# Three projections for sixteen heads, and another order of the banded layers, in an eight-core kernel

## The chip, the cores and the metric

The kernel runs on 8 cores of one Trainium2 chip. Each core has five engines with their own instruction streams: TensorE (PE; its weight loads are listed apart as PEld), VectorE (DVE), ScalarE (ACT), GpSimd (POOL) and SyncE (SP), which here only issues DMAs. Engines meet through semaphores. All cores run the same program, each on one of eight sequences, and they exchange nothing. The metric is the device time in microseconds (us) of the slowest core.

## The reference

The input x is 8 sequences of 512 rows with 128 features, in float32. Four residual blocks follow one another, each `x = x + layernorm(block(layernorm(x)))`:

- a gated attention with batch statistics over all eight sequences, which is why each core reads all of x;
- a mixture of 16 experts with a shared part;
- the **heads**: a mix of two attentions of 16 heads of 8 features, `out = alpha * softmax(q k^T / s) v + (1 - alpha) * softmax(q kp^T / s) v` with the same q and v and two key projections, then an output projection;
- the **banded layers**: two layers, each with an attention of 8 heads of 64 features and a feed-forward part.

The banded layer, cut to what matters:

```python
h = shift_token(x)                      # the upper 64 features come from the row before
q, k, v = split(h @ wqkv)               # 3 x 512 columns
q, k = l2norm(q) * qs, l2norm(k) * ks
q, k = rotary_xpos(q, k)                # rotation with a scale by position
sim = 8 * q k^T, masked to the own and the preceding window of 64 rows
x = x + softmax(sim) v @ wo
h = layernorm(shift_token(x)) @ w1 + b1
a, g = split(h)                         # 341 columns each
x = x + (a * gelu(g)) @ w2 + b2
```

## The kernel before, in words

Rows lie in four tiles of 128; most operations work on a 128x512 block of float32, one bank of the matmul results' memory (`ps`, eight banks).

**Heads.** Four heads make a group (G = 4), and a group has two steps, one for k and one for kp: STEPS = 8. A step has STEP = 8 bodies on PE, counted through all steps by k. In body k PE issues two score matmuls for the maxima (`scores_for_maxima`, L1351), two for the exponentials of an earlier step (`scores_for_exps`, L1377), a half of the weighting by v (`weigh`, L1389), and once a step the turn of the maxima (`turn_maxima`, from L1355: its first matmul is L1358), which subtracts the row maxima from q. DVE reduces each score bank to a maximum (`maxima`, L982), ACT takes the exponentials (L649). Three score banks go round, so PE waits for DVE at each.

So that the scores keep float32's precision with the faster fp32r matmul, each number is split into a rounded part and a remainder, and q and k are laid out in 32 rows for each head: three terms for each feature and a few rows of ones. Before the change the layout came from the weights: POOL builds `waug`, in which the weights of a group's four heads stand three times over, and one projection for each group and kind (`project_heads`, L1339, two float32 passes) gives the layout at once. ACT rounds it (`rounded`, L632), and DVE puts the remainder in the proper rows (`parts`, L971). That is 12 projections, two ahead of the loop and ten in it, at the bodies that `PROJECT_IN` names (2, 4, 11, 18, 20, 27, 34, 36, 43, 50). q and both k are kept for two groups (`q_max`, `kk`), so the operations of a later group wait for the reads of an earlier one. The values' projection (L1404) stands ahead of the loop.

**Banded layers.** All engines walk the same timetable of slots; every action of a tile stands at a slot of its own, relative to the tile's first (a tile starts every TILE = 4 slots), and what an engine issues within a slot has a fixed order. The slots are constants: `PROJECT` (the projections of q, k, v, L1464), `TURN` (the transposes of the rotated k and q, `turn_q_or_k`, L1474), 0 (`local_scores`: two matmuls that write the masks, L1484, and 32 of scores, L1493), `PROBS` (`turn_probs`, L1505, two halves), `WEIGH` (`local_weigh`, L1519), `OUTPUT` (`output_rows`, L1533). On DVE are the rotation (L1084 to L1093), the norms' sums (L1069), the scaling by them (L1101), the maxima of the scores (L1114, and the product L1117), the sums of the exponentials (L1123) with the reciprocals (L1125), and the output's addition (`output_added`, L1150). ACT has the squares and copies, the exponentials (L741) and `heads_out` (L748). POOL has the inverse norms (L531), the sum of the two rotated parts of q (`q_rows`, L540) and the product with the reciprocals (L545).

The feed-forward part works on halves of two tiles: `shift_upper` (L1541 to L1546) at `HALF_START`, statistics and normed rows on DVE (L1021 to L1035), then `turn_half` and `ff_up` / `ff_down` (L1559, L1568) from `HALF_FF`. The next layer starts `LAYER_SLOTS` after the one before; its first columns are turned at `-LEAD`, those of its second half at `LATE`.

A `stir` (L1215) is a matmul of constants whose result nobody reads.

## Time and profile before

| | |
|---|---|
| median of 3 runs | 375.24 us (374.83 to 375.45) |
| the profiled execution | 377.3 us |
| its span on the slowest core (core 7) | 374.7 us; the other seven 369.5 to 372.4 |
| PE busy | 313.9 us, 84% of the span |
| DVE, ACT, POOL busy | 237.5 (63%), 182.3 (49%), 91.1 (24%) |
| mean granted clock of PE, core 7 | 0.940; the others 0.949 to 0.957 |

The profile's page is taken on core 7, and all rows below are of it. Busy shares are averages over the span: the first 80 us are the first two blocks, 80 to 214 the heads, 222 to the end the banded layers. Times in rows are microseconds from the start of the span. A busy PE includes its stirs. The profiled execution took 2.6 us more than its span, and it was 2.06 us above the median.

### The profile page before, as it was taken

The page shows a single profiled execution, that of the slowest core. Times are in us where ns is not written, and L with a number is a line of the kernel's source. Part 1 is how long each engine was busy: PE and PEld are TensorE (multiplying, and loading weights), DVE is VectorE, ACT ScalarE, POOL GpSimd, SP SyncE. Part 2 cuts the span into 40 slices and gives each one's busy share as a digit, 9 for nine tenths or more (in the row PEclk, how much of TensorE's full clock was granted, in tenths as well). Part 3 has the DMA queues.
Part 4 walks back from the last instruction along what each step waited for, and adds up shares of the span by engine and source line. Part 5 has one row for each costly group of instructions (what it writes and reads, how often), then busy time and mean ns, then how long its engine had stood idle before and what let it go on. Part 6 is the DMA issues. An engine that isn't in the chain of part 4 may idle for free.

```text
span 374.7 us, 6044 instructions; the slowest of 8 cores (369.5 to 374.7 us)
## 1 busy us (share of the span) xinstructions
PE 313.9 (84%) x2232; PEld 171.4 (46%) x2232; DVE 237.5 (63%) x636; ACT 182.3 (49%) x363; POOL 91.1 (24%) x104
## 2 busy tenths in 40 slices
PE   0798999989999999999999889776768976776973
PEld 0574445534434433434443434444647533455742
DVE  2922752478887887888860168888443885765334
ACT  1543042111377777778777314545563563666201
POOL 1622254080000000000000024555420466272010
PEclk9999989989999999999999999899689996998867
DMA  7995000000000000000000001110000111000000
GB/s 163 274 301 206 0 1 3 1 0 2 0 0 2 3 0 2 0 3 0 2 2 0 3 0 28 30 30 16 2 0 2 28 28 31 14 2 3 0 15 14
DMA packets 5645, 11.30 MB, mean 30 GB/s; under 512 B 1472, under 2 KB 2880, under 8 KB 5488
## 3 DMA queue, kind: packets, MB, share of 16 engines
q1 hardware_dynamic: 5184, 10.35, 9.7%
q10 hardware_dynamic: 432, 0.57, 0.6%
q8 instruction: 17, 0.28, 0.3%
q14 instruction: 12, 0.10, 0.1%
HBM read 8.82 MB, written 0.26 MB: 24 GB/s over the span
## 4 chain that ended last, share of the span: by engine, by line
PE 58%; DVE 13%; ACT 10%; issue 10%; DVEq 4%; POOLq 2%; POOL 2%; DMA 1%; ACTq 0%
PE ps L1389 9%; PE ps L1351 7%; PE ps L1215 6%; PE ps L1377 4%; ACT l_p L741 4%; PE ps L1339 4%; PE ps L1464 3%; PE ps L1559 3%; PE ps L1533 3%; PE ps L1299 3%; PE ps L1312 3%; PE ps L1505 2%; PE ps L1493 2%; POOLq L462 2%; PE ps L1398 1%
## 5 line engine op out<-in xcount | busy, mean ns | idle before, releaser
L982 DVE TENSOR_REDUCE mx<-ps 128x1 fp32r<-128x512 f32 x128 | 81.0, 684 | 15.4 <-PE ps L1351 15.2
L649 ACT ACTIVATE arena<-ps 128x512 f32<-128x512 f32 x128 | 69.7, 597 | 17.1 <-PE ps L1377 15.2
L1215 PE MATMUL ps<-calm 128*128 128x512 bf16 x210 | 57.3, 395 | 0.7 <-DVE ln_ve L806 0.7
L499 POOL TENSOR_TENSOR ln_rs<-ln_ve,small 128x2 f32<-128x2 f32 (+1 forms) x10 | 8.3, 825 | 193.8 <-DVE ln_ve L806 148.0
L1389 PE MATMUL ps<-arena,v_aug 128*32 128x256 f32 x512 | 40.3, 390 | 2.9 <-ACT oT L670 2.9
L741 ACT ACTIVATE l_p<-ps,l_nb,l_sc 128x128 f32<-128x128 f32 x64 | 23.4, 468 | 25.3 <-DVE l_nb L1117 25.2
L1351 PE MATMUL ps<-kk,q_max 32*128 32x512 f32 x128 | 34.6, 494 | 0.3 <-DVE mx L982 0.2
L1215 PEld LDWEIGHTS ps<-calm 128*128 128x128 bf16 x210 | 18.6, 101 | 28.2 <-issue 12.0
L531 POOL TENSOR_TENSOR rn<-ssq,small 128x8 f32<-128x8 f32 x16 | 26.0, 1640 | 20.7 <-DVE ssq L1072 20.7
L1464 PE MATMUL ps<-wqkv_sb,hT 128*128 128x512 f32 x48 | 26.9, 648 | 3.2 <-ACT hT L681 1.8
L1377 PE MATMUL ps<-q_exp,kk 32*128 32x512 f32 x128 | 28.0, 407 | 0.0
L1351 PEld LDWEIGHTS ps<-kk,q_max 32*128 32x128 f32 x128 | 13.6, 181 | 27.5 <-DVE mx L982 21.8
L1505 PE MATMUL ps<-mats,l_p 128*128 128x128 f32 x64 | 12.3, 326 | 14.7 <-POOL l_p L545 9.1
L545 POOL TENSOR_TENSOR l_p<-l_p,l_rec 128x512 f32<-128x512 f32 x16 | 16.7, 1042 | 28.0 <-DVE l_rec L1125 27.9
L1389 PEld LDWEIGHTS ps<-arena,v_aug 128*32 128x32 f32 x512 | 10.5, 108 | 25.0 <-issue 13.2
L1474 PE MATMUL ps<-mats,arena 128*128 128x128 f32 x64 | 10.6, 290 | 8.9 <-DVE arena L1101 8.0
L1505 PEld LDWEIGHTS ps<-mats,l_p 128*128 128x128 f32 x64 | 8.8, 167 | 17.5 <-POOL l_p L545 13.6
L1377 PEld LDWEIGHTS ps<-q_exp,kk 32*128 32x128 f32 x128 | 14.6, 183 | 3.3 <-ACT arena L649 2.6
L955 DVE TENSOR_TENSOR hid<-ps,act_h 128x512 f32<-128x512 f32 x10 | 6.9, 690 | 13.9 <-ACT act_h L621 13.9
L1114 DVE TENSOR_REDUCE l_mx<-ps 128x4 f32<-128x512 f32 x16 | 11.0, 685 | 7.4 <-PE ps L1493 7.4
L731 ACT COPY arena<-ps 128x512 f32<-128x512 f32 x16 | 9.6, 599 | 12.4 <-PE ps L1505 12.4
L1474 PEld LDWEIGHTS ps<-mats,arena 128*128 128x128 f32 x64 | 7.6, 146 | 16.7 <-DVE arena L1101 11.6
(234 smaller groups left out, 537.3 us busy)
## 6 DMA issues: line engine op xcount, KB each, us to landing
arena<-x SPq DMA_DIRECT2D x4, 448.0 KB, 10.1
arena<-arena SPq DMA_DIRECT2D x14, 128.0 KB, 2.3
wqkv_sb<-wqkv SPq DMA_DIRECT2D x1, 1536.0 KB, 14.8
fw_sb<-fw SPq DMA_DIRECT2D x1, 682.0 KB, 14.0
wa_sb<-ew_a SPq DMA_DIRECT2D x1, 640.0 KB, 10.5
wd_sb<-ew_d SPq DMA_DIRECT2D x1, 640.0 KB, 13.0
arena<-c_rot SPq DMA_DIRECT2D x1, 512.0 KB, 11.8
wo_sb<-wo SPq DMA_DIRECT2D x1, 512.0 KB, 15.4
```

The source lines that it names most:

```text
L531: pool.tensor_tensor(rn[:, t, c, :], ssq[:, c, :], half_neg[:, 0:LH], ALU.pow)\
L545: pool.tensor_tensor(l_p[:, e:LH:2, :], l_p[:, e:LH:2, :], l_rec[:, e:LH:2].unsqueeze(2).to_broadcast([P, PAIRS, P]), ALU.mult)\
L649: act.activation(prob[:, w % 3, 2 * jp + i, :], ps[:, exp_bank(m), :], ACT.Exp, scale=HD ** -0.5).then_inc(s_exp, 1)
L741: last = act.activation(l_p[:, h, :], ps[:, 3 + e, a * P:(a + 1) * P], ACT.Exp, bias=l_nb[:, h:h + 1], scale=l_sc[:, t % 2, h:h + 1])
L982: dve.tensor_reduce(mx[:, s % 2, qt, c:c + 1], ps[:, 3 + n % 3, :], AX.X, ALU.max, negate=True).then_inc(s_amax, 1)
L1215: pe.matmul(ps[:, bank, :], calm[:, 0:P], calm[:, :], start=True, stop=True)
L1351: pe.matmul(ps[:, 3 + n % 3, :], q_max[r, g % 2, qt * P:(qt + 1) * P], kk[r, g % 2, a, :], start=True, stop=True).then_inc(s_aps, 1)
L1377: pe.matmul(ps[:, exp_bank(m), :], kk[r, g % 2, a, kt * P:(kt + 1) * P], q_exp[r, a, :], start=True, stop=True).then_inc(s_sps, 1)
L1389: last = pe.matmul(ps[32 * j:32 * j + 32, 6, half], v_aug[:, kt, 4 * (s // 2) + j, :], prob[:, w % 3, j, half], start=(kt == 0 and h == 0) ...
L1464: pe.matmul(ps[:, c, :], hT[:, t * P:(t + 1) * P], wqkv_sb[:, l, c, :], start=True, stop=True).then_inc(l_qkv, 1)
L1474: last = pe.transpose(ps[:, 6 - c, a * P:(a + 1) * P], qk_rows[:, c, a * P:(a + 1) * P], ident)
L1505: last = pe.transpose(ps[:, 5 + e, a * P:(a + 1) * P], l_p[:, 2 * a + e, :], ident)
```

## The change

Two parts of the kernel change in one version.

In the heads there are three projections, one for each kind (k, q, kp), with the plain weights of all 16 heads. ACT copies a projection rounded (`near`), DVE takes the remainder (`left`). Group 0's k and q are put in the layout by PE, two matmuls each with constant matrices `place`, and copied by ACT. All others (kp of group 0, all of groups 1 to 3) are put there by DMA from `near` and `left`, three transfers of 64 KB for each group and kind, 30 in all, issued by SP. The rows of ones are filled in ahead by POOL. `q_max` and `kk` hold all four groups. The projection of kp and that of the values go into the first two bodies.

In the banded layers the slots move: PROJECT one later, OUTPUT one earlier, the halves of the feed-forward two earlier, LATE three later, LAYER_SLOTS from 28 to 23. Within a slot, the transposes of k go behind the projections on PE, and `heads_out` goes between the two halves of the exponentials on ACT. Output rows always use bank 7. Stirs are added before the waits of `turn_probs` and after `local_weigh`, after the transposes of k, at the shifts, before the last chunk of `ff_up`, and, in the rest of the kernel, before each transpose of `turn_rows`.

```diff
-        PROJECT = -2 * TILE
-        TURN = PROJECT + 5
+        PROJECT = 1 - 2 * TILE
+        TURN = PROJECT + 4
-        OUTPUT = TILE + 2
-        HALF_START = (2 * TILE + 3, 4 * TILE + 3)
+        OUTPUT = TILE + 1
+        HALF_START = (2 * TILE + 1, 4 * TILE + 1)
         HALF_FF = (HALF_START[0] + 2, HALF_START[1] + 2)
-        LEAD, LATE = 1 - PROJECT, -3
+        LEAD, LATE = 1 - PROJECT, 0
-        LAYER_SLOTS = 28
+        LAYER_SLOTS = 23
...
+            def spread(g, kind):
+                dst = q_max[:, g, :] if kind == 0 else kk[:, g, kind - 1, :]
+                for r in range(3):
+                    src = (near, left)[TERMS[kind][r]]
+                    sp.dma_start(dst[r:P:4, :].bitcast(F32), src[32 * g:32 * g + 32, kind, :].bitcast(F32))\
+                        .then_inc(s_spread[g][kind], 16)
+            sp.wait_ge(s_ones, 1)
+            sp.wait_ge(s_near, 3)
+            sp.wait_ge(s_left, 3)
+            spread(0, 2)
+            for g in range(1, G):
+                for kind in KINDS:
+                    spread(g, kind)
...
-            for i in range(2):
-                rounded(i)
+            def placed(i):
+                act.wait_ge(s_placed, i + 1)
+                dst = (kk[:, 0, 0, :], q_max[:, 0, :])[i]
+                act.activation(dst, ps[:, (2, 6)[i], :], ACT.Identity, bias=(k_ones[:, 0:1], 0.0)[i]).then_inc(s_first, 1)
+            rounded(KINDS[0])
+            rounded(KINDS[1])
+            act.wait_ge(s_ones, 1)
+            placed(0)
+            placed(1)
+            rounded(KINDS[2])
...
-                t = tile_in(n, OUTPUT - 1)
-                if t is not None:
-                    heads_out(l, t)
...
                     exps(l, t, 0)
+                t = tile_in(n, WEIGH)
+                if t is not None:
+                    heads_out(l, t)
+                t = tile_in(n, 0)
+                if t is not None:
                     exps(l, t, 1)
...
-            def parts(i):
+            def remainder(kind):
+                dve.wait_ge(s_near, KINDS.index(kind) + 1)
+                dve.tensor_tensor(left[:, kind, :], ps[:, KIND_BANK[kind], :], near[:, kind, :].bitcast(F32), ALU.subtract)\
+                    .then_inc(s_left, 1)
...
                 for t in range(T):
+                    if idle is not None:
+                        stir(idle, 1)
                     if rows:
                         pe.wait_ge(rows, count + (t + 1))
...
-            def project_heads(i):
-                g, kind = i // 3, KINDS[i % 3]
-                pe.matmul(ps[:, proj_bank(i), :], waug[:, kind, g, :, :, :].rearrange("p j r d -> p (j r d)"),
-                          xT[:, :], start=True, stop=True).then_inc(s_proj, 1)
+            def project_heads(kind):
+                pe.matmul(ps[:, KIND_BANK[kind], :], w1_sb[:, kind, :], xT[:, :], start=True, stop=True).then_inc(s_proj, 1)
...
+            def place_first(i):
+                kind, bank = KINDS[i], (2, 6)[i]
+                pe.wait_ge(s_near, i + 1)
+                pe.matmul(ps[:, bank, :], place[:, 2 * i, :], near[:, kind, :], start=True, stop=False)
+                pe.wait_ge(s_left, i + 1)
+                pe.matmul(ps[:, bank, :], place[:, 2 * i + 1, :], left[:, kind, :], start=False, stop=True)\
+                    .then_inc(s_placed, 1)
+            project_heads(KINDS[0])
+            project_heads(KINDS[1])
+            stir(6, 1)
+            place_first(0)
             stir(6, 2)
+            place_first(1)
+            stir(7, 3)
...
+                if k == 0:
+                    project_heads(KINDS[2])
+                if k == 1:
+                    project_values()
...
-                if k in PROJECT_IN:
-                    pe.wait_ge(*free)
-                    project_heads(PROJECT_IN[k])
-                    free = (s_part, PROJECT_IN[k] + 1)
...
             def turn_probs(l, t, e):
-                pe.wait_ge(l_pn, half_no(l, t, e))
                 if t + 1 < T:
                     pe.wait_ge((l_kT, l_qT)[e], l * T + t + 2)
+                stir(5 + e, 1)
+                pe.wait_ge(l_pn, half_no(l, t, e))
...
                 last.then_inc(l_pv, 1)
+                stir(5, 1)
...
-                t = tile_in(n, TURN)
-                if t is not None:
-                    turn_q_or_k(l, t, 1)
...
+                t = tile_in(n, TURN)
+                if t is not None:
+                    turn_q_or_k(l, t, 1)
+                    stir(6, 1)
                 if n in HALF_START:
                     shift_upper(l, HALF_START.index(n))
+                    stir(sum_bank[HALF_START.index(n)], 2)
...
-                    if m == (2, 3)[h]:
+                    if m == 2:
+                        stir(sum_bank[h], 2)
                         ff_up(l, h, 2)
```

## Rows read from the trace of the kernel before

**Rows 1.** The page: the chain that ended last by engine, and the granted clock in 40 slices.
```profile
PE 58%; DVE 13%; ACT 10%; issue 10%; DVEq 4%; POOLq 2%; POOL 2%; DMA 1%; ACTq 0%
...
PEclk9999989989999999999999999899689996998867
```
**Rows 2.** Timeline (start, length, engine, line, form, count, idle before): the turns of maxima.
```profile
99.76 0.58 PE L1358 MATMUL ps<-q_max,ident_r 128*128 128x512 f32 x1
...
182.16 0.58 PE L1358 MATMUL ps<-q_max,ident_r 128*128 128x512 f32 x1
...
194.24 0.58 PE L1358 MATMUL ps<-q_max,ident_r 128*128 128x512 f32 x1
```
**Rows 3.** Timeline: a projection within a step, and the maxima behind it.
```profile
144.16 1.13 PE L1339 MATMUL ps<-xT,waug 128*128 128x512 f32 x2
...
145.75 1.29 DVE L982 TENSOR_REDUCE mx<-ps 128x1 fp32r<-128x512 f32 x2 [1.04 <-PE ps L1351]
```
**Rows 4.** Timeline: the start of the heads, and the end of the first step.
```profile
81.25 3.31 PE L1339 MATMUL ps<-xT,waug 128*128 128x512 f32 x4
...
86.56 1.29 DVE L982 TENSOR_REDUCE mx<-ps 128x1 fp32r<-128x512 f32 x2 [0.59 <-PE ps L1351]
...
96.51 3.73 DVE L982 TENSOR_REDUCE mx<-ps 128x1 fp32r<-128x512 f32 x6
```
**Rows 5.** An issue on SP's queue in the timeline, and the page's part on DMA issues.
```profile
227.71 0.51 SPq L441 DMA_DIRECT2D arena<-arena  x1
...
arena<-arena SPq DMA_DIRECT2D x14, 128.0 KB, 2.3
```
**Rows 6.** Timeline: first and last tile's masks of both layers, and the last instruction.
```profile
235.57 0.59 PE L1484 MATMUL ps<-band,ident_bf 128*128 128x512 bf16 x2
...
269.80 1.06 PE L1484 MATMUL ps<-band,ident_bf 128*128 128x512 bf16 x2
...
303.40 0.59 PE L1484 MATMUL ps<-band,ident_bf 128*128 128x512 bf16 x2
...
337.39 0.59 PE L1484 MATMUL ps<-band,ident_bf 128*128 128x512 bf16 x2
...
371.96 0.42 DVE L1145 TENSOR_TENSOR xa<-xa,xn 128x256 f32<-128x256 f32 x1
```
**Rows 7.** Timeline: tile 2 of layer 0, from masks to the sums.
```profile
258.90 0.59 PE L1484 MATMUL ps<-band,ident_bf 128*128 128x512 bf16 x2
...
259.30 0.69 DVE L1084 TENSOR_TENSOR wa_sb<-ps,rot 128x512 f32<-128x512 f32 x1
...
260.64 0.68 DVE L1114 TENSOR_REDUCE l_mx<-ps 128x4 f32<-128x512 f32 x1
...
261.60 2.91 ACT L741 ACTIVATE l_p<-ps,l_nb,l_sc 128x128 f32<-128x128 f32 x8 [1.91 <-DVE l_nb L1117]
...
263.14 0.69 DVE L1123 TENSOR_REDUCE l_sum<-l_p 128x4 f32<-128x512 f32 x1
```
**Rows 8.** Windows (length, busy and count by engine, granted clock, DMA): after tile 0's scores.
```profile
237.60:241.00 3.40, 1.19 (x7) 0.54 (x6) 3.25 (x6) 2.66 (x8) 2.19 (x2) 0.99 0.01 1
241.00:244.40 3.40, 3.40 (x12) 2.03 (x10) 2.64 (x7) 2.98 (x7) 1.04 (x1) 0.50 0.00 0
```
**Rows 9.** Timeline: the tail of layer 1.
```profile
344.00 1.11 PE L1505 MATMUL ps<-mats,l_p 128*128 128x128 f32 x4 [1.83 <-POOL l_p L545]
...
350.23 0.60 PE L1505 MATMUL ps<-mats,l_p 128*128 128x128 f32 x4
...
357.72 0.28 DVE L1150 TENSOR_TENSOR o_rows<-o_rows,ps 128x128 f32<-128x128 f32 x1
...
358.05 0.79 PE L1541 MATMUL ps<-o_rows,mats 128*128 128x128 f32 x2 [2.55 <-DVE o_rows L1150]
```
**Rows 10.** Timeline: a product on POOL and a small one on DVE.
```profile
238.52 1.26 POOL L540 TENSOR_TENSOR arena<-wa_sb 128x512 f32<-128x512 f32 x1
...
238.85 0.96 DVE L1117 TENSOR_TENSOR l_nb<-l_mx,l_sc 128x4 f32<-128x4 f32 x1
```

More of the change, by code:

```diff
@@ L116, in build @@
         one = small[:, 17:18]
-        q_low, k_low, kp_low, k_one, kp_one = (small[:, 32 + i:33 + i] for i in range(5))
+        k_ones = small[:, 32:34]
         rot_in = part(3 * 4 * N + 384, 4, T, LD)
@@ L268, in build @@
         s_proj = signal("s_proj")
-        s_rnd = signal("s_rnd")
-        s_part = signal("s_part")
+        s_ones = signal("s_ones")
+        s_near = signal("s_near")
+        s_placed = signal("s_placed")
+        s_first = signal("s_first")
+        s_left = signal("s_left")
+        s_spread = [[signal(f"s_spread{g}{kind}") for kind in range(3)] for g in range(G)]
         s_aps = signal("s_aps")
@@ L624, in _, with rounded @@
             columns(1, xT[:, :])
-            def rounded(i):
-                act.wait_ge(s_proj, i + 1)
-                if i >= 2:
-                    act.wait_ge(s_part, i - 1)
-                act.activation(rnd[:, i % 2, :], ps[:, proj_bank(i), :], ACT.Identity,
-                               bias=(0.0, k_one, kp_one)[KINDS[i % 3]]).then_inc(s_rnd, 1)
+            def rounded(kind):
+                act.wait_ge(s_proj, KINDS.index(kind) + 1)
+                act.copy(near[:, kind, :], ps[:, KIND_BANK[kind], :]).then_inc(s_near, 1)
             def shifts(s):
@@ L1000, in _ @@
             dve.wait_ge(c_heads, 1)
-            for i in range(2):
-                parts(i)
+            remainder(KINDS[0])
+            remainder(KINDS[1])
             for k in range(BODIES):
                 s, r = k // STEP - 1, k % STEP
+                if k == 1:
+                    remainder(KINDS[2])
                 if k < EXPS:
@@ L1202, in _, with turn @@
         def _(pe):
-            def turn(src, dst, rows=None, count=0):
+            def turn(src, dst, rows=None, count=0, idle=None):
                 for t in range(T):
+                    if idle is not None:
+                        stir(idle, 1)
                     if rows:
@@ L1274, in turn_rows @@
             def turn_rows(k, src):
-                turn(src, ps[:, 0, :], s_rows, tiles_before(k)).then_inc(s_turned, 1)
+                turn(src, ps[:, 0, :], s_rows, tiles_before(k), idle=5).then_inc(s_turned, 1)
             stir(0, 10)
@@ L1330, in _ @@
             turn_rows(1, xn)
-            stir(5, 2)
+            stir(5, 3)
             pe.wait_ge(s_cols, 1)
@@ L1714 @@
     }
-    for name, a in zip(("c_mat", "c_sel", "c_band", "c_small", "c_rot"), constants()):
+    for name, a in zip(("c_mat", "c_sel", "c_band", "c_small", "c_rot", "c_place"), constants()):
         arrays[name] = a
```

118 lines of the change are left out of this document (54 added, 64 removed).

## Prediction

> **What bounds the kernel now.** I read the chain of waits first [rows 1]: TensorE (PE) holds 58% of it, VectorE (DVE) 13% and ScalarE (ACT) 10%, and no engine beside PE has a stretch to itself. But the granted-clock line beneath shows that the span is not one stage: nearly full speed up to about slice 22 and dips to 6 and 7 in the last third, in the banded layers. So the two halves of the change have to be read in their own stages, and the averages decide nothing.
>
> *Heads.* The second view is the timeline of the matmul that opens each turn of the maxima, once in each of the eight steps [rows 2]: 99.76, then 182.16, last 194.24. Seven steps take 94.48 us. The last has no projection and takes 12.08; the other six hold eight projections (the ones done at k = 11 to 50). A step is paced by an alternation of PE and DVE: DVE takes 16 maxima, PE feeds it two matmuls at a time, ACT takes the exponentials beside it. A projection breaks this: its two passes hold PE for 1.13 us, and the next pair of maxima on DVE waits 1.04 us for PE [rows 3].
>
> *Banded layers.* The third view is the time of the masks' matmul, the first of a tile's scores [rows 6]: 235.57 to 269.80 for tiles 0 to 3 of layer 0, 303.40 to 337.39 for layer 1; the last add ends at 372.38. Within a tile the third view's engines hand over to each other [rows 7]: scores to the maxima on DVE (260.64), 2.91 us of exponentials on ACT, sums on DVE (263.14), and so on through POOL and back to PE. This is a latency chain in which PE is idle for much of the time, and idling is followed by half clock: PE is busy 1.19 of 3.40 us at 0.99, and the next 3.40 us are granted 0.50, the 1.2 GHz level [rows 8].
>
> **The change part by part.** The sum is made in the profiled run: it took 377.3 us, 2.6 more than its span of 374.7, and 2.06 more than the median of 375.24. I take 2.06 off at the end.
>
> *A. Eight projections leave the steps.* All seven steps should then last what the step without a projection lasts: 7 x 12.08 = 84.6 against 94.48, −9.9 us. Check: (94.48 − 84.6) / 8 = 1.24 a projection, and the rows show 1.13 held by PE and 1.04 of idle DVE, with some more behind it on DVE, where the parts' operation stands among the maxima. Bounds: eight times 1.04 less a step's own jitter, about −7, and, if the last step is itself longer than it needs be (16 maxima at 0.635 and a change of step of 1.2 make 11.4), −13.
>
> *B. The first eight bodies.* The third projection sat in them. First maximum at 86.56, the last six begin at 96.51 and take 3.73 [rows 4], so 13.7 us for sixteen; at 3.73/6 = 0.62 each the sixteen take 10.0, plus the remainder of the third kind on DVE (about 0.7, as a 128x512 operation of DVE with two inputs) and one wait for PE behind the third projection and the values (0.4 to 1.0): 11.5 to 11.8. −2.0 (0 to −3.5).
>
> *C. The start.* Before: two projections, 3.31 us at half clock, then the rounded copy, parts and the first maximum 5.31 us after 81.25 [rows 4]. After: projection (1.13), near copy (0.6), remainder (0.7), two placing matmuls (0.3 to 0.6 each), copy with the bias (0.65), for k and then for q half a step behind; the value projection and the table load have gone behind. At full clock that is again 5.2 us. It costs 0, between −1.3 (full clock, overlapped better) and +1.5 (half clock for all five matmuls).
>
> *The placed copies by DMA.* Thirty transfers of 64 KB are issued by SP, which has nothing else at that time. A comparable issue takes 0.51 us on its queue and a 128 KB transfer from the on-chip memory into itself lands after 2.3 us [rows 5]. Thirty issues at 0.56 us apart are 17 us, so the first kind (three transfers) is there some 4.5 us after the remainder, and is needed one step (11 us) later; group 1 is complete after twelve transfers, 9 us, and needed two steps later. Cover of 2.5 us and more: 0. Should the cover go (transfers one after another, 30 x 2.3 = 69 us), group 1 comes at 28 us, 5 to 8 us late; this is a rival below. In POOL's queue the constants' copies replace the building of the weights, while it idles: 0.
>
> The Trainium skill speaks against many small transfers ("DMA: Bandwidth & Descriptors", Rules for kernel authors): under 64 KB one pays mostly overhead. No run here shows 64 KB transfers between two places of the on-chip memory. By that rule the transfers are still overlapped, and the sum stands.
>
> *D. Stirs among the transposes of rows.* Four dummy matmuls before the transposes at the end of the heads lie on the path; the masks' pair, of a stir's shape, takes 0.59 [rows 6], so 0.3 each, some of it under a row's wait: +0.8 (0 to 1.7, which is four at about half clock).
>
> Heads: −9.9 − 2.0 + 0 + 0.8 = −11.1 (−9 to −13.5).
>
> *E. The banded layers.* I walked the new order with the old durations. Steady tile, 1 to 2: scores read at +1.74 (masks 0.59, 1.10 of scores), two maxima 1.70, the q rotation 1.3 that now stands between maxima and sums, sums and reciprocals 0.95, POOL's norm 1.04, the sum of q's parts now behind it 1.26, and then transposes, projection and stirs, 2.7 to 3.1: 11.1, against 10.90 to 12 now.
> Tile 0 to 1 gains a wait: the second half's columns (LATE 0) stand on ACT behind both exponentials, so the projection of k for tile 2 starts at 1.74 + 0.96 + 2.91 + 0.75 = 6.4 after the masks, and all PE work behind it is in order, 5.5 us: 11.9 in layer 0; in layer 1, where DVE has the sums of tile 1 first, 13.1.
> Tile 2 to 3: the statistics of half 0 (1.2 us) now stand on DVE ahead of the second reciprocal; the norm and the transposes follow: 12.7 against 10.90 [rows 6].
> Three tiles: 11.9 + 11.1 + 12.7 = 35.7 against 34.23 in layer 0, +1.5; 36.9 against 33.99 in layer 1, +2.9 [rows 6].
> From tile 3 to the next layer's masks: 33.9 against 33.60, +0.3: the projection of k comes 5 us earlier, but the reciprocal of tile 3 is 3.4 us later, with the hidden rows ahead of it on DVE.
> The tail, from the masks at 337.39 to the end, 35.0 us: today the first half's feed-forward stands between the two halves of tile 3's turned probabilities (344.00 and 350.23), and the last output add waits on DVE behind the finished rows (357.72, so that the second half starts at 358.05) [rows 9]. That wait of 6.2 us and one of 2.2 go; 4.4 of it comes back, since the feed-forward comes before tile 3's probabilities in DVE's queue: 31.0, −4.0.
> Warm sum: 1.5 + 2.9 + 0.3 − 4.0 = +0.7.
> Then the clock. In the new wait of tiles 0 to 1 PE is idle 4.4 and 5.6 us, and [rows 8] shows what follows: 3.40 us at 0.50, a loss of about 1.7 us each. The stirs are laid at such waits but are short; no row shows how much they hold. I charge half of 2 x 1.7: +1.7. E = +2.4, between −5 (the stirs also spare one or two of the existing half-clock stretches) and +11.
>
> Row for row there is one more thing. The maxima's small product takes 0.96 us under POOL's 1.26 us operation [rows 10], where the same form elsewhere takes 0.16. The new order puts the scaling of k, with two inputs from the on-chip memory, beside POOL's norm: up to +0.7 in each of eight tiles, or 0 where it doesn't meet; I leave it in the range. The Trainium skill ("SBUF — State Buffer", Who interferes with whom) says that such a pair shares a port, held for a whole instruction; by that rule and these rows the sum would be up to +5. The trace agrees with 0.96 against 0.16.
>
> Total −11.1 + 2.4 = −8.7: profiled run 368.6, median 366.5 us.
>
> **The rivals.**
> *The stirs hold the clock.* For: half-clock stretches now follow idle ones [rows 8], and stirs stand at most waits; sparing two stretches of 6.8 us saves 2 x 3. Against: most stirs last 0.3 us in a wait of 2 to 5. E = +0.7 − 6 = −5.3 gives 358.8; one stretch, 362.
> *The banded layers eat it (other side).* The new waits (columns behind both exponentials, half 0 on DVE ahead of the reciprocal) leave PE idle in both layers, each followed by half clock, and POOL meets DVE in each tile: 0.7 + 3.4 + 5.6 + another 2 from two more stretches = +11.7 gives 375.9. It decides once the banded loss is over 11.1. For: DVE is late to the reciprocal at tile 3 in my walk. Against: it needs every one of them.
> *Parts late.* Transfers not overlapped: −8.7 + 7 = −1.7, 373.6. Against: an issue each 0.56 us [rows 5].
> *The steps don't shrink to 12.08,* because DVE and ACT fill a step by themselves: −5 in A, 371.4. Against: the last step [rows 2].
>
> **How the numbers follow.** Forecast, 363 to 371: 0.54. Stirs hold the clock, 358.5 to 363: 0.22. Steps don't shrink, 370 to 373: 0.07. Parts late, 372 to 376: 0.06, half of it still faster. Other side: 0.11, of which 0.02 ends at no change. The measurement can tell 0.2%, 0.75 us. Faster 0.54 + 0.22 + 0.07 + 0.03 = 0.86; same 0.03; slower 0.11. The range 359.5 to 374 leaves out the far stirs' side and the other side, some 0.2.
>
> **What would show it.** Steps right: distances of 12.1 between the turns of the maxima, no wait of DVE over 0.6 in them. B: sixteen maxima in under 12 us. Parts: the waits at the first scores of each group. E: tile distances of 12, 11 and 12.7, tail of 31; half clock behind tile 0's scores. I would be wrong in the heads if a step still takes 13, and in the banded layers if tiles are under 11 or the clock stays full there.

## The result: the heads gain, the banded layers lose more

The changed kernel takes 377.78 us (median of 4, 377.38 to 378.15), the kernel before 375.03 beside it: a ratio of 1.0072 (95% interval 1.0055 to 1.0090), slower by 0.7%, where 366.5 was forecast. The profiled run took 377.61 us with a span of 376.1 on core 7.

The page after, its chain by engine and its granted clock, to be laid beside [rows 1]:

```profile
PEclk9999999999999999999999998898999888978897
...
PE 53%; DVE 12%; ACT 11%; issue 10%; POOL 6%; DVEq 4%; POOLq 2%; DMA 1%; ACTq 0%
```

PE has lost 5 points of the chain and POOL won 4: more of the chain that ended last runs through POOL. The turns of the maxima in the timeline, the first and the last of the eight and one between, answer to [rows 2]:

```profile
98.80 0.58 PE L1379 MATMUL ps<-q_max,ident_r 128*128 128x512 f32 x1
...
172.10 0.58 PE L1379 MATMUL ps<-q_max,ident_r 128*128 128x512 f32 x1
...
184.19 0.58 PE L1379 MATMUL ps<-q_max,ident_r 128*128 128x512 f32 x1
```

The last comes at 184.19, not 194.24: the heads are 10.05 us ahead. The masks of the tiles and the end, which answer to [rows 6]:

```profile
226.68 0.59 PE L1522 MATMUL ps<-band,ident_bf 128*128 128x512 bf16 x2
...
265.78 0.59 PE L1522 MATMUL ps<-band,ident_bf 128*128 128x512 bf16 x2
...
301.44 0.60 PE L1522 MATMUL ps<-band,ident_bf 128*128 128x512 bf16 x2
...
341.79 0.59 PE L1522 MATMUL ps<-band,ident_bf 128*128 128x512 bf16 x2
...
373.03 0.43 DVE L1161 TENSOR_TENSOR xa<-xa,xn 128x256 f32<-128x256 f32 x1
```

The first masks come 8.89 us earlier than before, the end 1.08 later. From the masks to the end it is 373.46 − 226.68 = 146.78 against 136.81: the banded layers lost 9.97. The other cores tell the same, only more so: 145.7 to 146.7 on cores 0 to 6, while before they have 134.0 to 134.6 on all but core 7, which was the laggard then. On the mean of the eight cores the first masks come 8.3 us earlier, and the banded layers take 146.4 us against 134.7, 11.7 more.

### The profile page after: what moved, and what is told of

It reads as the page before. It is cut to its first block, busy times and chain, and to the rows that moved or that the text cites. A ratio compares the mean times of both kernels' runs of the same rounds, so it can differ in the third digit from the quotient of the medians.

```text
span 376.1 us, 6112 instructions; the slowest of 8 cores (373.8 to 376.1 us)
## 1 busy us (share of the span) xinstructions
PE 311.7 (83%) x2277; PEld 172.1 (46%) x2277; DVE 233.1 (62%) x627; ACT 178.3 (47%) x357; POOL 95.3 (25%) x98
## 3 DMA queue, kind: packets, MB, share of 16 engines
q1 hardware_dynamic: 6624, 12.58, 11.7%
## 4 chain that ended last, share of the span: by engine, by line
PE 53%; DVE 12%; ACT 11%; issue 10%; POOL 6%; DVEq 4%; POOLq 2%; DMA 1%; ACTq 0%
PE ps L1410 9%; PE ps L1233 8%; PE ps L1372 7%; PE ps L1398 4%; PE ps L1502 4%; ACT l_p L761 4%; PE ps L1317 3%; POOL rn L544 3%; PE ps L1512 2%; PE ps L1330 2%; POOLq L475 2%; PE ps L1544 2%; PE ps L1531 1%; PE ps L1419 1%; ACT arena L659 1%
## 5 line engine op out<-in xcount | busy, mean ns | idle before, releaser
L998 DVE TENSOR_REDUCE mx<-ps 128x1 fp32r<-128x512 f32 x128 | 80.7, 686 | 12.0 <-PE ps L1372 11.7
L1233 PE MATMUL ps<-calm 128*128 128x512 bf16 x269 | 77.4, 392 | 0.7 <-DVE ln_ve L828 0.7
L512 POOL TENSOR_TENSOR ln_rs<-ln_ve,small 128x2 f32<-128x2 f32 (+1 forms) x10 | 8.3, 825 | 168.2 <-DVE ln_ve L828 136.3
L1502 PE MATMUL ps<-wqkv_sb,hT 128*128 128x512 f32 x48 | 29.2, 704 | 12.7 <-ACT hT L701 11.8
L1233 PEld LDWEIGHTS ps<-calm 128*128 128x128 bf16 x269 | 24.8, 102 | 31.1 <-issue 10.0
L1372 PE MATMUL ps<-kk,q_max 32*128 32x512 f32 x128 | 33.2, 494 | 0.0
L1512 PE MATMUL ps<-mats,arena 128*128 128x128 f32 x64 | 13.1, 341 | 6.9 <-DVE arena L1117 5.5
L1502 PEld LDWEIGHTS ps<-wqkv_sb,hT 128*128 128x128 f32 x48 | 9.3, 219 | 16.8 <-ACT hT L701 12.7
L1512 PEld LDWEIGHTS ps<-mats,arena 128*128 128x128 f32 x64 | 9.8, 179 | 15.6 <-DVE arena L1117 9.3
L1062 DVE SCALAR_TENSOR_TENSOR hid<-ps,fb_sb,act_h 128x256 f32<-128x256 f32 (+1 forms) x12 | 5.6, 481 | 18.0 <-ACT act_h L716 17.6
L738 ACT COPY kT<-ps 128x512 f32<-128x512 f32 x8 | 4.7, 587 | 24.9 <-PE ps L1512 24.9
L1595 PE MATMUL ps<-xT,fw_sb 128*128 128x256 f32 (+1 forms) x48 | 12.6, 401 | 4.5 <-DVE hid L1062 4.3
## 6 DMA issues: line engine op xcount, KB each, us to landing
arena<-c_rot SPq DMA_DIRECT2D x1, 512.0 KB, 11.9
```

What stands on the lines that cost most here:

```text
L998: dve.tensor_reduce(mx[:, s % 2, qt, c:c + 1], ps[:, 3 + n % 3, :], AX.X, ALU.max, negate=True).then_inc(s_amax, 1)
L1233: pe.matmul(ps[:, bank, :], calm[:, 0:P], calm[:, :], start=True, stop=True)
L1372: pe.matmul(ps[:, 3 + n % 3, :], q_max[r, g, qt * P:(qt + 1) * P], kk[r, g, a, :], start=True, stop=True).then_inc(s_aps, 1)
L1502: pe.matmul(ps[:, c, :], hT[:, t * P:(t + 1) * P], wqkv_sb[:, l, c, :], start=True, stop=True).then_inc(l_qkv, 1)
L1512: last = pe.transpose(ps[:, 6 - c, a * P:(a + 1) * P], qk_rows[:, c, a * P:(a + 1) * P], ident)
L1595: last = pe.matmul(ps[0:m, up_bank[h] + c % 2, H2 * a:H2 * a + H2], fw1_sb[:, l, w:w + m], xT[:, H2 * h:H2 * h + H2], start=True, stop=True)
```

## The experiments

All 18 runs below were on chips that held the clock down through the heads on most cores, where the kernel before takes 389 to 391 us; each ratio is to it on the same chip. The windows view (length, busy time and count of PE, PEld, DVE, ACT, POOL, granted clock, DMA) of 50 us within the heads, first of the changed kernel in the first comparison, then of the heads' part alone (h1 below) on such a chip:

```profile
110.00:160.00 50.00, 47.95 (x439) 22.02 (x432) 43.51 (x76) 39.30 (x74) 0.00 (x0) 1.00 0.01 1
```
```profile
110.00:160.00 50.00, 48.85 (x378) 19.76 (x374) 40.19 (x66) 35.47 (x66) 0.00 (x0) 0.81 0.05 13
```

1.00 against 0.81, and 439 against 378 matmuls in the same 50 us: a step of the heads takes 13.80 there and 12.32 at full clock. The old heads slow down as much: in b1, b2 and b3 below, which have them, the seven steps take 103.0 us on such cores against 94.5 in the first comparison, and the new ones 93.6 against 85.4. So the steps gain 9.4 us there, and 9.1 at full clock. What is smaller there is the gain at the start: the new heads' first maximum comes at 91.95 and the old ones' at 90.74 (means of 80 and of 24 cores), where at full clock both come at about the same time. On core 2 of h1 the 0.81 ends at 182 us, ahead of the banded layers. These are compared by the distances between the tiles' masks. This table has them, worked out from the timelines (each on the slowest core of the profiled run):

| kernel | ratio to before | layer 0: tiles 0-1, 1-2, 2-3 | to layer 1 | layer 1: 0-1, 1-2, 2-3 | tail | masks to end |
|---|---|---|---|---|---|---|
| before (core 7) | | 11.80 11.53 10.90 | 33.60 | 12.83 12.06 9.10 | 34.99 | 136.8 |
| changed | 1.0072 | 14.19 11.10 13.81 | 35.66 | 15.08 11.46 13.81 | 31.67 | 146.8 |
| changed, again | 1.0098 [1.0074, 1.0123] | 14.27 11.10 13.76 | 35.64 | 15.13 11.41 13.81 | 31.15 | 146.3 |
| h1 heads alone | 0.990 | 13.05 10.88 11.81 | 33.45 | 12.83 12.05 9.11 | 35.26 | 138.4 |
| d1 h1 without stirs of the rows | 0.987 | 13.03 11.14 11.81 | 33.57 | 12.83 12.04 9.09 | 35.37 | 138.9 |
| b1 banded part alone | 1.025 | 13.99 11.10 13.81 | 35.65 | 15.07 11.19 13.81 | 31.30 | 145.9 |
| b2 its order without its stirs | 1.040 | 12.92 10.97 14.09 | 37.28 | 15.43 10.97 14.08 | 35.45 | 151.2 |
| b3 its stirs in the old order | 1.0015 [1.0003, 1.0028] | 12.86 10.90 11.24 | 34.45 | 11.57 11.54 9.65 | 34.07 | 136.3 |
| f1 columns first | 0.9983 [0.995, 1.0015] | 11.04 11.09 15.03 | 35.65 | 13.63 11.09 12.79 | 31.99 | 142.3 |
| f2 half 0 a slot later | 1.011 | 12.85 11.19 12.73 | 38.71 | 15.04 11.47 13.26 | 31.88 | 147.1 |
| f3 f1 and f2 | 1.000 | 11.04 11.09 12.72 | 38.65 | 13.35 11.09 12.36 | 31.80 | 142.1 |
| g1 f1 and statistics on DVE | 0.995 [0.9922, 0.9977] | 11.04 11.10 12.62 | 35.65 | 13.47 11.10 12.63 | 31.99 | 139.6 |
| g2 f1 and hidden rows on DVE | 0.9964 [0.9943, 0.9986] | 11.04 11.11 15.03 | 35.66 | 13.63 11.10 12.78 | 32.01 | 142.4 |
| g3 f1 and both | 0.997 [0.995, 0.999] | 11.04 11.09 14.88 | 35.65 | 13.64 11.10 12.63 | 31.83 | 141.9 |
| k1 g1, projections at the old slot | 1.016 | 13.13 12.02 13.98 | 42.15 | 12.78 12.20 11.11 | 31.63 | 149.0 |
| k2 g3, feed-forward later on PE | 0.972 | 11.03 11.10 12.63 | 30.56 | 12.01 11.09 13.44 | 29.39 | 131.3 |
| k3 k1 and k2 | 1.005 | 12.37 12.31 11.11 | 37.04 | 14.17 12.53 13.64 | 29.40 | 142.6 |
| k4 d1 and b3's stirs | 0.983 | 12.04 11.87 10.46 | 33.70 | 11.83 12.05 9.64 | 34.40 | 136.0 |
| m1 changed, k2's move alone | 0.9873 [0.9849, 0.9898] | 13.69 11.19 13.80 | 30.54 | 15.26 11.10 13.75 | 29.40 | 138.7 |
| m2 k2 without stirs of the rows | 0.9705 [0.968, 0.973] | 11.04 11.10 14.87 | 30.57 | 12.00 11.10 12.63 | 29.42 | 132.7 |

A ratio without an interval is one of medians.

To read this table one has to know that the slowest core doesn't stand for all. The cores of one run meet stretches at half clock (0.50, the 1.2 GHz level) at different places, and a distance depends on whether one lies in it. The windows view over tiles 2 to 3 of layer 0, in this order: the kernel before on cores 7 and 5, the changed kernel again on cores 6 and 2, f1 on core 1, g1 on core 5, k1 on core 4:

```profile
258.90:269.80 10.90, 8.21 (x96) 7.03 (x94) 5.93 (x16) 6.03 (x14) 6.79 (x5) 0.77 0.00 0
258.00:267.10 9.10, 6.42 (x97) 5.07 (x95) 5.92 (x16) 5.93 (x14) 6.78 (x5) 1.00 0.00 0
267.94:281.70 13.76, 9.64 (x103) 7.32 (x102) 10.44 (x29) 6.11 (x15) 7.71 (x6) 0.88 0.05 12
266.73:279.53 12.80, 8.30 (x105) 6.06 (x103) 10.46 (x29) 6.12 (x15) 7.72 (x6) 1.00 0.05 13
265.54:278.33 12.79, 8.29 (x105) 6.05 (x103) 10.45 (x29) 6.12 (x15) 7.72 (x6) 1.00 0.05 13
265.51:278.13 12.62, 8.29 (x104) 6.04 (x102) 10.30 (x29) 6.12 (x15) 7.69 (x6) 1.00 0.05 13
269.93:281.04 11.11, 8.07 (x104) 5.94 (x102) 8.94 (x26) 5.99 (x14) 7.04 (x6) 1.00 0.01 3
```

Wherever no half clock falls into it, this distance is the same to a few hundredths, over all cores and both layers: 9.09 to 9.12 in the old order (15 times, in before, h1, d1), 12.78 to 12.80 in the new one (28 times, in the changed kernel again, f1, g2, b1, m1), 12.62 or 12.63 with the statistics moved (29 times, in g1, g3, k2, m2) and 11.11 to 11.13 with the projections at the old slot (24 times, in k1, k3). With half clock in it the new order takes 13.4 to 15.0. The means from the masks to the end over the eight cores are 134.7 before, 146.4 changed, 139.6 f1, 139.1 g1, 141.5 g2, 139.8 g3, 136.5 m1, 131.9 k2, 131.7 m2.

### Which part, and order or stirs

Four kernels: the hunks of the heads alone (h1), those of the banded layers alone (b1), the latter without the added stirs (b2), and only these stirs put into the kernel before (b3):

```diff
+                stir(5 + e, 1)                                    # turn_probs, b1 and b3
+                stir(5, 1)                                        # local_weigh
+                    stir(6, 1)                                    # after turn_q_or_k(l, t, 1)
+                    stir(sum_bank[HALF_START.index(n)], 2)        # after shift_upper
+                        stir(sum_bank[h], 2)                      # before ff_up(l, h, 2)
```

> The heads' part of the change alone, with the stirs in the transposes of rows; the banded layers as before. Theory (the order of the banded layers costs what the heads gain): the last turn of the maxima came 10.0 us earlier in the changed kernel and the first masks 8.9 us earlier, and nothing else differs, so 375.0 - 9 = 366 us, ratio 0.976. Rival (the two parts disturb each other, by the DMAs or a shifted phase of the clock): well above that, 369 or more.

> The banded part of the change alone, order and stirs; heads as before. Theory (the order costs it): the masks-to-end stretch was 146.8 us against 136.8, so 375 + 10 to 12 = 385 to 387 us, ratio 1.027 to 1.032. Rival (the two parts disturb each other): under 380.

> The banded part's order alone, without its stirs; heads as before. Theory (the order costs it, the stirs neither help nor hurt much): 384 to 389 us, the tile distances of the changed kernel. Rival (the stirs stand on the path and cost it): 375 to 379, since without them the order would cost the 0.7 us of the warm walk and one or two half-clock stretches.

> The stirs of the banded part alone, in the order of before; heads as before. Theory (the order costs it): within 2 us of 375. Rival one (the stirs cost it): 380 or more. Rival two of the prediction (stirs hold the clock): 370 or less, with the half-clock stretches of the banded layers gone.

Measured: 386.07, 399.75, 405.69 and 390.70 beside 389.98. The banded part alone has the changed kernel's tile distances to within 0.4, so the parts don't disturb each other in that direction; it costs 9.8 us by itself. The order costs it, and not the stirs: without them it is 15.7, which neither its theory nor its rival had. In the old order the same stirs are worth nothing (0.7 longer); in the new one they save some 6, most of it in the tail (35.45 to 31.30). The heads gave 3.9 and not 9: at the first masks 7.3 us on these chips (242.35 against 249.69 in b1 to b3, means), mostly for the later first maximum, and from the masks on they lost part of it (138.4 against 134.4 on most cores of before), which the last section takes up. The changed kernel once more, on these chips:

> The changed kernel once more, beside the three others on the same chip. If the clock is held down in the heads again (before at about 390), the heads give only the 5 to 6 us that the heads' part alone showed there, and the banded layers take 10 to 12: 394 to 396. Else 377 to 378.

393.4 beside 389.9: slower by 3.5, not quite the sum of the parts (−3.9 + 9.8 = +5.9). That the heads alone had met the worse places for the clock would explain it, but is not shown.

### Tiles 0 to 1: the columns

The timeline of the changed kernel behind tile 0's masks (226.68): exponentials and the second copy of the columns on ACT, and the projection of k for tile 2 on PE.

```profile
229.32 2.91 ACT L761 ACTIVATE l_p<-ps,l_nb,l_sc 128x128 f32<-128x128 f32 x8 [2.72 <-DVE l_nb L1133]
...
232.47 0.37 ACT L701 COPY hT<-ps 64x255 f32<-64x255 f32 x1
...
232.89 3.78 PE L1502 MATMUL ps<-wqkv_sb,hT 128*128 128x512 f32 x4 [4.22 <-ACT hT L701]
```

And its windows there:

```profile
229.20:232.60 3.40, 0.00 (x0) 0.00 (x0) 3.25 (x9) 3.26 (x10) 2.05 (x3) 0.91 0.00 0
232.60:236.00 3.40, 3.11 (x4) 1.41 (x5) 1.06 (x3) 0.24 (x1) 3.40 (x3) 0.50 0.00 0
236.00:239.40 3.40, 3.40 (x16) 2.53 (x15) 0.72 (x2) 1.83 (x4) 0.00 (x1) 0.59 0.00 0
```

PE does nothing at all in the first row, since ACT has the columns behind both exponentials; then its work runs at 0.50, the 1.2 GHz level, for 6.8 us (232.0 to 238.8). The projections take 3.78 us. The test moves the columns on ACT (f1), moves the first half of the feed-forward a slot later (f2), and does both (f3):

```diff
+                if n == LATE:
+                    columns_late(l, 1)          # now ahead of exps(l, t, 0)
...
-        HALF_START = (2 * TILE + 1, 4 * TILE + 1)
+        HALF_START = (2 * TILE + 2, 4 * TILE + 1)
```

> The changed kernel with one move on ScalarE: the second half's columns stand ahead of tile 0's exponentials, not behind both. Theory (the projection of k waits for the columns behind the exponentials): the distance of tiles 0 to 1 falls from 14.2 and 15.1 to about 11.5 and 12.5, the half-clock stretch behind it goes, and the time is 5 to 6 us under the changed kernel's (ratio to before 0.991 to 0.994 where heads run at full clock). Rival (the distance is set by DVE and POOL anyway): under 1 us less.

> The changed kernel with the first half's feed-forward one slot later (its shift at slot 10, so that its statistics stand behind tile 2's second reciprocal, and its hidden rows behind tile 3's first). Theory (half 0 on DVE delays the reciprocals): tiles 2 to 3 from 13.8 to 11.5 in both layers, tile 3's first product on POOL at 5 to 6 us after its masks and not 9.7, in all 5 to 8 us under the changed kernel. Rival (the feed-forward's later end takes it back in front of the next layer and in the tail): within 2 us of the changed kernel.

> Both moves in the changed kernel. Theory: the gains add, 10 to 13 us under the changed kernel, so 365 to 368 us where before takes 375 (ratio 0.973 to 0.981). Rival (each only uncovers the next wait): less than the larger of the two alone plus 1 us.

With the columns first, the same rows of f1, whose masks are at 241.93:

```profile
244.34 0.37 ACT L701 COPY hT<-ps 64x255 f32<-64x255 f32 x1
...
244.74 2.55 ACT L761 ACTIVATE l_p<-ps,l_nb,l_sc 128x128 f32<-128x128 f32 x7
244.76 1.12 PE L1502 MATMUL ps<-wqkv_sb,hT 128*128 128x512 f32 x2 [0.83 <-ACT hT L701]
```

The projection starts 2.83 after the masks and not 6.21, the exponentials at nearly the same time as before (2.81 against 2.64), and the distance is 11.04 in place of 14.2; in layer 1, 13.63 in place of 15.1. The columns were the cause, of the wait and of the half clock behind it: in layer 0, seven of f1's eight cores have none of it in this distance and take 11.03 or 11.04. f2 shortened tiles 2 to 3 by 1.1 and 0.6 but gave 3.1 back in front of the next layer: its rival held, and f3 is no better than f1.

### Tiles 2 to 3: the statistics

So the moves were made on DVE alone:

```diff
-                if n in HALF_START:                                   # g1, g3
+                if n in (HALF_START[0] + 1, HALF_START[1]):
...
-                    if m == 1:                                        # g2, g3
+                    if m == (2, 1)[h]:
                         hidden(l, h, 0)
                         hidden(l, h, 1)
```

> The changed kernel with the columns ahead of tile 0's exponentials, and on VectorE alone the first half's statistics one slot later, behind tile 2's second reciprocal. Theory (the statistics in front of the reciprocal hold up tile 2's probabilities): tiles 2 to 3 at 11.5 to 12.5 and not 13.8 to 15, 3 us less than with the columns alone. Rival (the shared port or the shift's own wait sets that distance): no change there.

> The changed kernel with the columns ahead, and on VectorE alone the first half's first hidden rows one slot later, behind tile 3's first reciprocal. Theory (the hidden rows, waiting for the gelu behind both exponentials and a table load, hold up tile 3's probabilities for 4.4 us): the stretch from tile 3 to the next layer and the tail both 2 to 4 us shorter (35.65 to about 33, 32 to about 29). Rival (PE's feed-forward behind them is what tile 3 waits for): under 1 us.

> All three moves. Theory: masks to the end in 133 to 136 us, so the banded layers cost nothing against before, and the whole is 8 to 12 us under the changed kernel. Rival: the gains don't add, over 140.

With the statistics behind tile 2's second reciprocal tiles 2 to 3 are at 12.6 in both layers of g1's slowest core, 1.2 under the changed kernel, not the 11.5 hoped for. But 1.0 of this is half clock that this core didn't meet there. By the rows above, without half clock, the move is worth 0.16 (12.63 for 12.79), and its rival was right. The timeline of the changed kernel also shows the scaling of k on DVE and the sum of q's parts on POOL beside each other, which take 0.69 in the kernel before and 1.26 [rows 10].

```profile
258.05 1.18 DVE L1117 TENSOR_TENSOR arena<-arena,rn 128x512 f32<-128x512 f32 x1
258.64 1.72 POOL L553 TENSOR_TENSOR arena<-wa_sb 128x512 f32<-128x512 f32 x1
```

This doesn't set the distance apart either: the same 1.18 and 1.72 stand in the steady tile, at 246.95 and 247.54, and that takes the walked 11.1. g2 moved nothing beyond 0.03 against f1, from tile 3 on as well. That theory fell, and its rival named the next test.

### From tile 3 on: the feed-forward on PE

The timeline of tile 3 in the changed kernel, masks at 265.78: hidden rows on DVE, PE's third chunk, the first product on POOL, the transposes of the probabilities.

```profile
273.64 0.88 DVE L1062 SCALAR_TENSOR_TENSOR hid<-ps,fb_sb,act_h 128x256 f32<-128x256 f32 x2 [4.41 <-ACT act_h L716]
...
274.18 1.09 PE L1595 MATMUL ps<-xT,fw_sb 128*85 128x256 f32 x4 [2.13 <-DVE hid L1062]
...
275.44 1.04 POOL L558 TENSOR_TENSOR l_p<-l_p,l_rec 128x512 f32<-128x512 f32 x1 [10.66 <-DVE l_rec L1141]
...
276.54 0.66 PE L1544 MATMUL ps<-mats,l_p 128*128 128x128 f32 x4 [0.15 <-POOL l_p L558]
```

And with the hidden rows behind the reciprocal (g2, masks at 281.00):

```profile
286.21 1.04 POOL L558 TENSOR_TENSOR l_p<-l_p,l_rec 128x512 f32<-128x512 f32 x1 [6.20 <-DVE l_rec L1141]
...
289.40 1.09 PE L1595 MATMUL ps<-xT,fw_sb 128*85 128x256 f32 x4 [2.13 <-DVE hid L1062]
...
291.44 0.60 PE L1544 MATMUL ps<-mats,l_p 128*128 128x128 f32 x4
```

The product comes 5.21 after the masks and not 9.66, but the transposes still 10.4: they stand on PE behind the feed-forward's third chunk and down-projection, which wait for the hidden rows, which wait for the gelu behind both exponentials and a table load. So the rest of half 0's feed-forward was put one slot later on all engines, behind the transposes (k2, with LAYER_SLOTS 24); k1 put the projections back to their old slot, with LATE at −1 because the columns must precede them; k3 does both:

```diff
-                    if m == 2:
+                    if m == (3, 2)[h]:              # PE: third ff_up, first ff_downs; ACT gelu 2; DVE hidden 2
-                    if m == 3:
+                    if m == (4, 3)[h]:              # PE: last ff_down; DVE ff_rows
-        LAYER_SLOTS = 23
+        LAYER_SLOTS = 24
```

> The changed kernel with the columns ahead of the exponentials, the statistics behind tile 2's second reciprocal, and the projections back at their old slot (PROJECT -8 with the columns' transposes one slot before tile 0). Theory (a projection one slot later puts the rotation of q and the scaling of k of the next tile behind the maxima and the reciprocals on VectorE): tiles 2 to 3 from 12.6 to 9 to 11 in both layers, as before the change, tiles 1 to 2 at 11.1 to 11.6, so 3 to 6 us less than with those two moves alone. Rival (the shift and its statistics set that distance): 12 to 12.6 as there.

> The two moves, the first hidden rows behind the reciprocal on VectorE, and the rest of the first half's feed-forward one slot later on all engines, so that on TensorE it stands behind the transposes of tile 3's first probabilities; the next layer starts one slot later. Theory (TensorE's feed-forward, waiting for the hidden rows, holds up tile 3, which is why the hidden rows alone moved nothing): the first product of tile 3 at 5 to 6 us after its masks and not 9.7, the tail from 32 to 28 to 30, tile 3 to the next layer 33 to 35. Rival (what is late there is the second half's own chain): tail at 31.5 to 32.

> All moves of the two kernels before together. Theory: masks to the end in 130 to 134 us, less than the 134 to 137 of the kernel before, the whole at a ratio to before of 0.97 to 0.98 even where the clock is held down. Rival: they don't add, over 138.

> The changed kernel with the feed-forward's move alone: the first half's hidden rows, third chunk and down-projection one slot later, the next layer one slot later; columns and statistics as in the changed kernel. Theory (TensorE's feed-forward in front of tile 3's transposes is a term of its own): tile 3 to the next layer about 30.5 and the tail about 29.4 as in the kernel with all moves, tiles 0 to 1 and 2 to 3 at about 14 and 13.8 as in the changed kernel, masks to the end 138 to 140. Rival (the move works only with the columns and statistics out of the way): 33 or more from tile 3 on, over 142 in all.

k2's timeline on a core with full clock (core 2), masks at 260.13:

```profile
265.34 1.04 POOL L558 TENSOR_TENSOR l_p<-l_p,l_rec 128x512 f32<-128x512 f32 x1 [6.20 <-DVE l_rec L1141]
...
266.44 0.66 PE L1544 MATMUL ps<-mats,l_p 128*128 128x128 f32 x4 [0.25 <-POOL l_p L558]
...
268.53 1.09 PE L1595 MATMUL ps<-xT,fw_sb 128*85 128x256 f32 x4 [1.01 <-DVE hid L1062]
```

The transposes now come 6.3 after the masks, the third chunk behind them. Tile 3 to the next layer falls from 35.65 to 30.56, the tail from 32.0 to 29.4, layer 1's tiles 0 to 1 from 13.5 to 12.0: 131.3 from the masks to the end, and 379.53 us beside 390.51. The move by itself (m1) has the same 30.54 and 29.40 with the other distances as in the changed kernel (within 0.5), 385.4 beside 390.5: it is a term of its own. The 5.1 in front of the next layer hold the wait and the clock together: with the feed-forward at its early slot a stretch at half clock lay in that distance on all cores of seven runs (changed twice, f1, g1, g2, g3, b1), with the later slot on none of three (k2, m1, m2). k1 is longer than g1 in five of eight distances, and k3 than k2 in all but tiles 2 to 3 of layer 0 and the tail: putting the projections back does not pay. These two moved the second half's columns too, so this is no clean test of the projections. But it shows a term of tiles 2 to 3: without half clock they take 11.1 in both layers, 1.5 under g1 and k2. So of the 3.7 between 9.10 before and 12.79 the statistics are 0.16 and the slot of the projections or columns 1.5; half 0's whole feed-forward a slot later is worth 1.7 there (11.06 on cores 5 and 7 of f3 in layer 1). Whether these two add was not run, and why they cost this stays open: DVE has 10.5 us of work in that distance and had 5.9, by the rows under the table, but that this is the limit is not shown.

### The stirs among the rows' transposes, and the best version

> The heads' part alone, without the stirs in the transposes of rows; banded layers as before. Theory: where before takes 375, the heads give 10.0 at the last turn of the maxima and the stirs took back about 1: 365 us, ratio 0.974. Where the clock is held down in the heads, as in the four runs before these (before 390), 385. Rival (the stirs of the transposes pay for themselves by the clock): as the heads with them or slower.

> The heads' part without the stirs of the transposes of rows, the banded layers in the old order with the new stirs. The heads alone left the banded layers at 138 to 139 us on several cores, where the old kernel takes 134 to 137; theory (the earlier start has moved the half-clock stretches into worse places, and stirs spare some of them): 134 to 137, 2 to 3 us under the heads alone, ratio 0.98. Rival (the heads' part costs the banded layers something else): 138 again.

> All moves that gained (columns ahead of the exponentials, statistics behind the reciprocal, the first half's feed-forward behind tile 3's transposes), and no stirs in the transposes of rows. Theory: the masks 0.8 us earlier after the last turn of the maxima (41.7 and not 42.5), masks to the end 131 to 133: 1 us under the kernel with those stirs, a ratio of 0.968 to 0.972 where the clock is held down in the heads. Rival (without those stirs the clock falls in the layer norm): no gain, 0.972 or over.

d1 is 384.34 beside 389.40. From the last turn to the masks it takes 41.62, with the stirs 42.48: they cost 0.86. k4, old order with stirs, is 383.74 beside 390.51, its banded layers 135.4 to 138.2 on the eight cores, 136.4 on the mean where d1 has 137.5. m2, all moves that gained and no stirs among the rows, is 379.07 beside 390.54, 11.5 us less: faster than before and than the changed kernel (393.4), and 0.5 under k2, which the spread of k2's runs (378.7 to 380.6) covers. On a chip with the clock of the first comparison no version with these moves was timed. On the two cores of k2's profiled run that had it, the span was 359.1 and 361.5; on such cores of all its runs it was 359.1 to 363.3, where before has 369.0 to 374.1 on the same chip:

```profile
core 0: 376.3 us, clock 0.909
...
core 2: 359.1 us, clock 0.986
```

## Why the prediction was wrong

**Heads, −11.1 forecast, −8.9 measured at the first masks.** A was nearly right: seven steps take 85.39 us, forecast 84.6. C was right: the first maximum comes at 86.31, before at 86.56. The transfers' cover held: the last of the 30 is issued at 106.80 and one lands after 2.1 us, while the second step is not yet over (its turn is at 110.49) and group 1 not yet begun; no wait for them stands in the list of waits.

```profile
106.80 0.58 SPq L440 DMA_DIRECT2D kk<-near  x1
...
kk<-near SPq DMA_DIRECT2D x14, 64.0 KB, 2.1
```

"Parts late" is out. This is also what the rule of the Trainium skill on small transfers ("DMA: Bandwidth & Descriptors", Rules for kernel authors) comes to here: nearly the same 2.1 us for 64 KB as 2.3 for 128 KB [rows 5], but overlapped. B saved 0.72 and not 2.0, and the fault lies in the old time. The new one was forecast rightly: sixteen maxima take 11.71, forecast 11.5 to 11.8. But before they took 12.43 and not 13.7, since I had run the count to the end of the eighteenth. The windows of DVE's maxima alone (length, busy time and count, clock, DMA), before up to the seventeenth and to the end of the eighteenth, then after up to the seventeenth:

```profile
86.55:98.95 12.40, 10.03 (x16) 1.00 0.00 1
86.55:100.25 13.70, 11.32 (x18) 1.00 0.00 1
```
```profile
86.30:97.98 11.68, 9.93 (x16) 1.00 0.28 74
```

D's +0.8 was 0.86 by d1 against h1; the changed kernel's stretch from the last turn to the masks is 1.16 longer.

**Banded layers, E, +2.4 forecast, +9.97 measured.** The step that failed is the charge for the clock, +1.7 in all, behind tile 0 and nowhere else. The waits were named rightly and in the right places: the distances 11.9, 11.1, 12.7, 33.9, 13.1, 11.1, 12.7, 31.0 of the walk stand against 14.19, 11.10, 13.81, 35.66, 15.08, 11.46, 13.81, 31.67 on core 7, which is 9.3 us more in all. The steady tile of layer 0 is exact, and every place with a new wait is longer. Where a core meets no half clock, or meets it at another place, the walk's number comes out; only for tiles 0 to 1 no core shows it:

- *The clock behind tile 0.* I charged half of one half-clock stretch of 3.40 us, 0.85, for each layer. On core 7 it is 6.8 us in each, with the late projections in it: +2.3 and +2.0. Cores 2 and 6, with 3.4 us of it in layer 0, take 13.01 and 13.18 there. The stir that I hoped would halve it stands behind the wait's projections on PE and couldn't run in it.
- *Tiles 2 to 3,* +1.1 in each layer, where I had charged no clock. It is all clock: without it the changed kernel takes 12.80, the walk's 12.7. DVE beside POOL, which I had left in the range, stands in the steady tile as well, and that is exact.
- *From tile 3 on,* +1.8 in front of layer 1 and +0.7 in the tail, again with no clock charged. On core 4 of the changed kernel's second profiled run the distance is 34.08, the walk's 33.9; its half-clock stretch comes 9.5 us after tile 3's masks, on core 7 of the first one 24.2. Core 6 of the first one has none in the tail and takes 31.14 there, the walk's 31.0.

```profile
273.40:276.80 3.40, 3.40 (x17) 3.11 (x16) 1.77 (x6) 1.04 (x2) 2.17 (x2) 0.50 0.00 0
```
```profile
290.00:293.40 3.40, 3.32 (x7) 2.02 (x8) 2.70 (x6) 0.56 (x1) 1.67 (x2) 0.50 0.01 2
```

From tile 3 on the delay was sized rightly, but only half of its cause was named. I blamed the hidden rows in DVE's queue alone. g2 takes them away, which frees the product and gains nothing; k2 and m1, with the rest of the feed-forward behind the transposes too, gain. So the feed-forward stood ahead of tile 3 on PE as well: work moved earlier on a queue in order takes its wait with it to whatever stands behind. The move on PE without the one on DVE was not run.

**The rival on the other side** had it: columns behind both exponentials, half clock behind each, POOL against DVE, +11.7 and 375.9 us, and a chance of 0.11. Its places were right and its half clock was the cause; the loss is 9.97 on core 7 and 11.7 on the mean of the cores, though not by POOL and DVE, so that its 11.7 is met is luck. It decided, since the heads gave 8.3 to 8.9 and not 11.1. I held that it needed every one of its waits; it needed only that none of them be hidden. (In the chances its 0.02 of no change is counted as slower: by the terms same is 0.05 and slower 0.09.)

One more part of the miss is the base. I took the sum from core 7, whose banded layers took 136.81 while the others took 134.0 to 134.6; after, all cores are level. Core 7's end moved by 1.08 us, the mean of the eight cores' ends by 3.4, and the median time by 2.75.

**"The stirs hold the clock"** is false for these waits, though in the new order the stirs are worth 6 us (b2).

## What to carry to other kernels

When a piece of work is moved earlier in an in-order queue, ask what it waits for at its new place and which instruction stands behind it: here the columns moved ahead on ACT gave 6.8 us and the feed-forward put back by a slot 9.9 (f1 and m1 against the changed kernel, means over the cores), both work off the critical path that had been put with its wait in front of work on it. A new idle time of PE is to be priced with the half-clock stretch that follows, for the work which then runs in it. A distance read on one core may hold such a stretch or miss it: before a microsecond is given to a move, the granted clock in that distance is to be read on all cores, as the 1.2 and the 0.16 of g1 show. And a change of two parts is to be timed by parts: each had a clear sign, and the sum hid a gain of 9 us behind a loss of 10; the three moves of k2 turned that loss into a gain of some 3 more (131.9 against 134.7, means).

## What the runs showed of the hardware

The clock granted in a long busy stretch differs: 1.00 in the heads of the first comparison and on some cores later, 0.81 on most cores of the experiments, where the same matmul of 0.58 us takes 0.66. What it takes from the steps of the old and of the new heads is nearly the same (94.5 to 103.0 and 85.4 to 93.6), so what the steps gain could be read at either clock.

And the clock couples stages that share nothing. With the heads' part alone the banded instructions are unchanged, but start earlier, and in one run they take 138.4 us on two cores and 134.3 on a third (tiles 0 to 1 at 13.05, 13.05 and 11.80), with 36 us at half clock on the first two and 27 on the third. The rows of tiles 2 to 3 show it one distance at a time: the same instructions take 12.79 us on every core without half clock there, and 13.4 to 15.0 on those with it. Why a stretch falls where it does on a core no run here shows.
